# Uneven pacing of the adjacency builds in pass 1, and a deeper ring of one-hots

### What does this kernel compute?

```python
x = layernorm(x + L0(x, edge_index, weight, attn_l, attn_r))   # attention, needs rows src/dst of the first n edges
x = layernorm(x + L1(x, W, edge_index))                        # segment_sum(norm * (x @ W)[src], dst)
x = layernorm(x + L2(x, edge_index, edge_weight, W1, b1, W2, b2))   # two weighted layers with relu
x = layernorm(x + L3(x, W, edge_index))                        # segment_sum over src of val * (x @ W.T)[dst]
```

### What does the change do?

The number of chunks for a block's build is no longer the same for all: `pace()` gives each block a share of the chunks from 28 to 768 by fixed weights (17.3 for a weighted block, 13.8 for a block of `D1`, 12.9 for the others), which comes to 17.4, 13.9 and 13.0 chunks. A block's permutation is spread over 9 chunks where it was 12. The one-hots `M` of pass 1 are written four chunks ahead of their use where it was one, in a ring of seven tiles where it was four; the tiles take the room of a filler that nothing reads. The wait of a pair one-hot for the last reader of its buffer names that reader alone.

```diff
-PITCH, PERM = 15, 12
+PERM, FIRST_PAIR, LAST_PAIR = 9, 28, 6
+NM1, HOT_AHEAD = 7, 4
-FILL_C = 254
+FILL_C = 1
-def pairs_from(i):
-    return PITCH * (i + 1) + PERM + 4
+def pace():
+    work = [17.3 if b >= NBW else 13.8 if b in D1 else 12.9 for b in BORDER]
+    scale = (chunks_of(1) - FIRST_PAIR - LAST_PAIR) / sum(work)
+    return [FIRST_PAIR + sum(work[:i]) * scale for i in range(NBK + 1)]
+PACE = pace()
 def spread_units():
-    first = [pairs_from(BORDER.index(b)) for b in D1]
-    room = min(y - x for x, y in zip(first, first[1:])) - PITCH - 24
-    return [[x + PITCH + 4 + u * room // NBK for u in range(NBK)] for x in first]
+    first, last = ([PACE[BORDER.index(b) + n] for b in D1] for n in (0, 1))
+    room = min(y - x for x, y in zip(last, first[1:])) - 24
+    return [[int(x + 4 + u * room / NBK) for u in range(NBK)] for x in last]
...
-        k = PITCH * i
-        S_.append((max(k - 2, 0), ("dup", i)))
-        V_ += [(k, ("cellhot", i)), (k + 7, ("pick", i)), (k + 8, ("pack", i)), (k + 9, ("over", i)), (k + 10, ("less", i)),
-               (k + 11, ("slots", i)), (k + PITCH - 1, ("load", i))]
-        T_ += [(k + 1, ("totals", i)), (k + 4, ("rank", i))]
-        S_.append((k + 2, ("totals", i)))
-        k += PITCH
+        k = int(PACE[i])
+        S_.append((max(k - 30, 0), ("dup", i)))
+        V_ += [(k - 28, ("cellhot", i)), (k - 21, ("pick", i)), (k - 20, ("pack", i)), (k - 19, ("over", i)), (k - 18, ("less", i)),
+               (k - 17, ("slots", i)), (k - 15, ("load", i))]
+        T_ += [(k - 27, ("totals", i)), (k - 24, ("rank", i))]
+        S_.append((k - 26, ("totals", i)))
         for c in range(NC):
-            V_.append((k - 1 + c * PERM // NC, ("place", i, c)))
-            T_.append((k + c * PERM // NC, ("permute", i, c)))
-        S_.append((k + PERM + 1, ("cells", i)))
-        k = pairs_from(i)
+            V_.append((k - 14 + c * PERM // NC, ("place", i, c)))
+            T_.append((k - 13 + c * PERM // NC, ("permute", i, c)))
+        S_.append((k - 3, ("cells", i)))
         for j in range(NPOS):
-            at_ = k + j * PITCH // NPOS
+            at_ = int(PACE[i] + j * (PACE[i + 1] - PACE[i]) / NPOS)
...
+        M_more = [sb(f"M{i}", [P, P]) for i in range(NM, NM1)]
-        M = [tiles(onehots)(f"M{i}", [P, P]) for i in range(NM)]
+        M = [tiles(onehots)(f"M{i}", [P, P]) for i in range(NM)] + M_more
...
-                w.wait_ge(s_mm, m - NM + 1)
+                w.wait_ge(s_mm, m - (NM1 if p == 1 else NM) + 1)
...
-                        w.wait_ge(s_pc, batch_end(before))
-                        if BORDER[before // NBT] in D1:
-                            w.wait_ge(s_cc, ...)
-                        if BORDER[before // NBT] >= NBW:
-                            w.wait_ge(s_wg, ...)
+                        j_ = before // NBT
+                        if BORDER[j_] in D1:
+                            w.wait_ge(s_cc, ...)
+                        elif BORDER[j_] >= NBW:
+                            w.wait_ge(s_wg, ...)
+                        else:
+                            w.wait_ge(s_pc, batch_end(before))
...
-                onehot(p, 0)
-                end = chunks_of(p)
+                end, ahead = chunks_of(p), HOT_AHEAD if p == 1 else 1
+                for k in range(ahead):
+                    onehot(p, k)
                 for k in range(end):
-                    if k + 1 < end:
-                        onehot(p, k + 1)
+                    if k + ahead < end:
+                        onehot(p, k + ahead)
```

More of the change, by code:

```diff
@@ L357, in build_steps @@
             T_.append((k, ("unit1", d, u)))
-    V_.append((PITCH * NBK + NC, ("bad",)))
+    V_.append((int(PACE[NBK - 1]), ("bad",)))
     return by_due(V_), by_due(S_), by_due(T_)
@@ L1351, in onehot @@
                 b, c = block_of(p, k), k % NC
-                w.wait_ge(s_mm, m - NM + 1)
+                w.wait_ge(s_mm, m - (NM1 if p == 1 else NM) + 1)
                 if p == 1:
-                    ins = e.tensor_scalar(M[m % NM][:, :], iot[:, :], dlo[:, b, c:c + 1], None, ALU.is_equal)
+                    ins = e.tensor_scalar(M[m % NM1][:, :], iot[:, :], dlo[:, b, c:c + 1], None, ALU.is_equal)
                 else:
@@ L1461, in behind_ @@
                         before = n_ - NB
-                        w.wait_ge(s_pc, batch_end(before))
-                        if BORDER[before // NBT] in D1:
-                            w.wait_ge(s_cc, batch_end(before) - NPOS * (before // NBT - counted_before(before // NBT)))
-                        if BORDER[before // NBT] >= NBW:
-                            w.wait_ge(s_wg, batch_end(before) - NPOS * (before // NBT - weighed_before(before // NBT)))
+                        j_ = before // NBT
+                        if BORDER[j_] in D1:
+                            w.wait_ge(s_cc, batch_end(before) - NPOS * (j_ - counted_before(j_)))
+                        elif BORDER[j_] >= NBW:
+                            w.wait_ge(s_wg, batch_end(before) - NPOS * (j_ - weighed_before(j_)))
+                        else:
+                            w.wait_ge(s_pc, batch_end(before))
                     done(e.tensor_tensor(doh[n_ % NB][:, :, 0:g], irepD[:, :, 0:g], value(1, P), ALU.is_equal), ("doh", n_))
@@ L2132, in aggregate @@
                         w.wait_ge(s_g[slot], arrived)
-                        e.matmul(ps, M[m % NM][:, :], G[slot][:, 0:D + 1], start=c == 0, stop=c == NC - 1).then_inc(s_mm, 1)
+                        e.matmul(ps, M[m % NM1][:, :], G[slot][:, 0:D + 1], start=c == 0, stop=c == NC - 1).then_inc(s_mm, 1)
                     else:
```

### What did one profiled run look like?

The page is one execution under the profiler, slowest core; times in us unless marked ns, Lnnn a source line. Parts: engine busy times, 40 slices in busy tenths (PEclk is TensorE's granted clock), DMA queues, the critical chain, the costliest instruction groups (busy, mean ns, idle before and its releaser), DMA issues.

```text
span 3339.7 us, 60052 instructions
## 1 busy us (share of the span) xinstructions
PE 3139.7 (94%) x19102; PEld 2590.9 (78%) x19102; DVE 2290.8 (69%) x8981; ACT 1808.4 (54%) x4835; POOL 1929.5 (58%) x1934
## 2 busy tenths in 40 slices
PE   6788999999999997889999999899999998999998
PEld 5666778777878776578888888688888886888887
DVE  6657898988898997667777777566666664233333
ACT  3555878878877876534444444344444453323232
POOL 6727676766676675577777777577777771000000
PEclk8888999999999999999999999899999999999999
DMA  6246777877777777766666666776767666444443
GB/s 199 76 176 189 233 232 243 254 223 244 237 232 241 252 224 254 235 207 204 203 208 204 201 204 193 238 214 209 216 208 217 209 201 229 155 147 142 161 167 117
DMA packets 336458, 684.53 MB, mean 205 GB/s; under 512 B 61414, under 2 KB 185132, under 8 KB 335242
## 3 DMA queue, kind: packets, MB, share of 16 engines
q1 hardware_dynamic: 243498, 430.56, 38.2%
q0 software_dynamic: 90704, 248.22, 26.4%
q10 hardware_dynamic: 1936, 1.84, 0.2%
HBM read 489.58 MB, written 190.82 MB: 204 GB/s over the span
## 4 chain that ended last, share of the span: by engine, by line
PE 77%; DVE 9%; DMA 6%; ACT 4%; issue 2%; POOL 1%; SPq 1%; ACTq 0%; DVEq 0%
PE PS L2087 26%; PE PS L2164 14%; PE PS L2133 7%; PE PS L2135 7%; PE PS L2065 4%; PE PS L2041 3%; PE PS L2014 3%; PE PS L1882 2%; PE PS L1883 2%; DMA G<-T,idx 2%; PE PS L2058 2%; DVE soh L1469 2%; PE PS L2101 1%; DVE S L1453 1%; POOL G L2196 1%
## 5 line engine op out<-in xcount | busy, mean ns | idle before, releaser
L2235 POOL DMA_INDIRECT G<-T,idx x1782 | 1805.2, 1013 | 742.7 <-PE PS L2133 238.9
L2087 PE MATMUL PS<-H,aw 128*128 128x256 f32 x4116 | 1056.8, 382 | 6.3 <-DMA aw<-AW 6.3
L1710 ACT ACTIVATE R<-G,wD 128x256 fp32r<-128x256 f32 x1008 | 511.5, 508 | 686.9 <-PE PS L2135 603.9
L2087 PEld LDWEIGHTS PS<-H,aw 128*128 128x128 f32 x4116 | 774.2, 192 | 119.7 <-issue 6.7
L1363 DVE SCALAR_TENSOR_TENSOR R<-G,wD,R 128x256 fp32r<-128x256 f32 x1008 | 488.6, 485 | 373.2 <-ACT R L1710 370.1
L2135 PE MATMUL PS<-R,Mr 128*128 128x512 f32 x1008 | 586.6, 583 | 26.3 <-DVE R L1363 24.5
L2133 PE MATMUL PS<-G,M 128*128 128x257 f32 x1548 | 501.7, 408 | 33.3 <-DMA G<-T,idx 20.4
L2164 PE MATMUL PS<-HH,cr 128*128 128x512 f32 x2205 | 501.5, 389 | 2.0 <-DVE cr L1547 2.0
L2164 PEld LDWEIGHTS PS<-HH,cr 128*128 128x128 f32 x2205 | 413.5, 188 | 89.9 <-DVE cr L1547 4.2
L1768 ACT CAST atp<-PS 128x512 bf16<-128x512 f32 x588 | 341.7, 582 | 116.9 <-PE PS L2014 87.5
L2133 PEld LDWEIGHTS PS<-G,M 128*128 128x128 f32 x1548 | 262.9, 195 | 74.3 <-DVE M L1354 16.0
(11 more groups left out here) (252 smaller groups left out, 4260.9 us busy)
## 6 DMA issues: line engine op xcount, KB each, us to landing
aw<-AW SPq DMA_DIRECT2D x294, 448.0 KB, 3.6
AT<-atp SPq DMA_DIRECT2D x539, 128.0 KB
br<-AT SPq DMA_DIRECT2D x77, 896.0 KB, 4.8
AW<-awp SPq DMA_DIRECT2D x264, 256.0 KB
G<-T,idx POOLq DMA_INDIRECT x1782
AT<-atf SPq DMA_DIRECT2D x49, 256.0 KB
T<-tst SPq DMA_DIRECT2D x96, 128.0 KB
H<-T SPq DMA_DIRECT2D x12, 896.0 KB, 10.9
```

The lines of the kernel that those rows point to most:

```text
L1710: e.activation(R[m % NR][:, 0:D], G[slot][:, 0:D], ACT.Copy, scale=wD[:, k // NC, k % NC:k % NC + 1]).then_inc(s_rw, 1)
L2087: ins = e.matmul(ps, aw[n_ % NAW][:, s_ % 7, :], H[:, s_, :], start=s_ == 0, stop=s_ == NBK - 1)
L2235: e.indirect_dma_start(G[slot][:, 0:D], None, TAB[p][0:N, :], bass.IndirectOffsetOnAxis(ap=idx[:, block_of(p, k), k % NC:k % NC + 1], axis ...
```

### How long did it take before?

| what | value |
|---|---|
| time, median of 3 runs | 3348.28 us (3342.3 to 3353.15) |
| the profiled execution: time, span | 3341.5 us, 3339.7 us |
| granted TensorE clock, mean | 0.977 |
| PE, PEld busy over the span | 94%, 78% |
| DVE, ACT, POOL busy over the span | 69%, 54%, 58% |
| pass 1 | about 300 to 1404 us of the span |

### What happened to the run time?

Run time went down by 0.53%.

| | before | after |
|---|---|---|
| time, median of 9 runs | 3348.34 us (3342.3 to 3355.79) | 3329.89 us (3323.2 to 3339.43) |
| ratio, 95% interval | | 0.9947 (0.9931 to 0.9963) |
| span of the profiled execution | 3339.7 us | 3323.4 us |

The account below looks back on a forecast made before the run. TensorE (weighted stretches) and VectorE (unweighted) bound pass 1 by turns. Moving chunks was about neutral; steadier buffers and ready one-hots were to save about a quarter of 55 us idle, 14 us: 3334 us, range 3306 to 3358.

Parts of the forecast that it names:

- some 55 us of TensorE's idle time: Pass 1: the most that perfect overlap could give back, about 50 us in the 1000 us stretch, some 55 in the pass.
- the quarter of the idle time: Pass 1: the summed gain, about a quarter of the 55 us of idle time, 14 us.
- the wait that was to give most of it: Pass 1, TensorE's wait for one-hots M: one-hots ready when VectorE is late save most of 11.0 us.
- the part that was taken as neutral: Pass 1: about 34 us of TensorE's work moves from unweighted stretches into weighted ones; that alone is about neutral.
- Its way to the slower side: Weighted stretches grow by 34 us, unweighted shrink by some 21: about 3361 us; chance 0.22 of slower by over 0.3%.
- one-hots in store help: Pass 1: one-hots standing ready when VectorE is late save most of the 11.0 us for M, part of the 19.5.

### Why was the prediction right on the time and wrong on its cause?

**The main cause: the uneven shares carry the gain.** A build is the work on one block's adjacency; it hangs on so many chunks of pass 1, 15 for every block before. Of the 49 blocks 22 are weighted, six are the `D1` blocks, and 21 are neither. With all of the change but the one-hots the kernel took 3329.71 us (ratio to the kernel before 0.9955), with all of it 3329.89 (0.9947). With the one-hots alone it took 3345.01 us (1.0005), with the new dates alone 3344.57 (0.9997). With everything but the shares, on an equal pitch of 15.0 chunks, it took 3342.81 us (0.9981, interval 0.9962 to 1.0). So of the 18 us the shares carry some 11 (0.9981 to 0.9947; the two intervals, down to 0.9962 and up to 0.9963, just touch), and the rest, not clearly told from nothing, belongs to the dates, the one-hots and the changed wait together. The kernel with the equal pitch also ends its builds five chunks earlier, which no run tells apart from the shares, and how much of the gain is due to the pattern of dates that the shares bring with them stays open (below).

**How they do it, as far as it is shown: in the change unweighted builds gave up chunks at a high price per chunk, and weighted builds took them at a low one.** The table has the mean length of a build over the 41 in the middle of pass 1 (19 weighted, 6 `D1`, 16 others), from the start of the gathered product at which its first pair step falls due to that of the next (read from the traces' order of instructions, one execution each), with the chunks of a build in brackets:

| | weighted | `D1` | others |
|---|---|---|---|
| before | 26.95 us (15) | 19.90 us (15) | 18.75 us (15) |
| all of the change, equal pitch of 15.0 | 26.85 us (15) | 19.94 us (15) | 18.75 us (15) |
| all of the change, equal pitch of 15.1 | 27.04 us (15.1) | 21.44 us (15.1) | 19.44 us (15.1) |
| half of the proportion | 27.81 us (16.3) | 20.97 us (14.5) | 18.20 us (14.1) |
| the change | 27.67 us (17.4) | 21.32 us (13.9) | 17.27 us (13.0) |
| more than the proportion | 29.38 us (19.0) | 20.47 us (12.2) | 15.91 us (11.8) |

An unweighted build gets 1.48 us shorter for 2 chunks, 0.74 us per chunk; a weighted one 0.72 us longer for 2.43 chunks, 0.30 us per chunk. With all of the change but the one-hots the lengths are nearly the same (27.73, 21.28 and 17.34 us). Idle time takes up a part of the weighted builds' chunks: over the 19 of them TensorE was idle for 28.8 us before and for 21.4 after, 0.4 us less in each; in the 44th build, a weighted one, it was busy for 26.76 of 27.8 us before and for 28.2 of 28.2 after. The six `D1` builds grow by 1.4 us each, though they too have fewer chunks; why was not tried.

Two things limit this account. First, it prices only a part of the gain. By these means all 49 builds together save some 7 us (22 x 0.72 + 6 x 1.42 - 21 x 1.48), and the chunks that went from ahead of the first pair step and from behind the last build save 5.9, while pass 1 got 21.4 us shorter. Most of what is missing lies in the last seven builds, which took 10.7 us less: the three weighted ones among them took 91.6 us where they took 95.7, shorter with more chunks, and not longer. The granted TensorE clock over these seven builds was 0.94 of full speed before and 0.97 after, which is worth at most some 5 us (an estimate: 0.06 of 168.9 us against 0.03 of 158.2 us); but with 19.0 chunks for a weighted build they took 158.0 us at 0.95 as well. Second, half of the proportion has the prices the other way round: 0.86 us longer for 1.27 chunks in a weighted build, 0.68 us per chunk, and 0.55 us shorter for 0.94 chunks in an unweighted one, 0.59 us per chunk. That kernel took 3346.1 us, no less than the kernel before.

**Right: where the change acts and how much it gives.** The prediction put the gain in pass 1 and asked for 14 of some 55 us of TensorE's idle time there: 3334 us. Pass 1 fell from 1170.1 to 1148.7 us and the time to 3329.9 us. That 14 and 18 us lie so close is luck: the quarter of the idle time was not worked out from a wait, the wait that was to give most of it gave nothing, and the part that was taken as neutral gave the gain. Nor did much idle time go: over pass 1 TensorE was idle for 86.3 us before and 82.4 after (the 55 us leave out the stretch from the pass's start at 234 to 300 us), and what fell was its busy time, from 1083.8 to 1066.3 us for the same products (ends of products are modelled, so the split is rough). Against the kernel with the equal pitch of 15.0 both fell about alike, idle time from 92.9 us and busy time from 1075.7, as this row of its windows view has it, with its pass 1 in 1168.5 us:

```profile
234.00:1402.50 1168.50, 1075.65 (x9068) 851.92 (x9069) 1008.26 (x4915) 886.44 (x2959) 791.65 (x772) 0.98 0.75 236
```

**Wrong: that the uneven pace is about neutral.** The prediction moved 0.63 us of TensorE's work per chunk into the weighted builds, where TensorE is the fuller engine, and took what leaves the unweighted ones as about its equal. Its way to the slower side had 0.63 us of growth against perhaps 0.4 us saved on VectorE. Both terms were mis-sized for these shares: 0.30 us of growth and 0.74 us saved. The price of 0.63 us, the busy time of a chunk's product, was a price for a stretch without idle time, and the weighted builds had some left. From 17.4 to 19.0 chunks a weighted build grows by 1.71 us, about 1.07 us per chunk, and the kernel with those shares took 3332.86 us, no better than the change. So the way that was named to the slower side, weighted stretches that grow by all that is moved into them, is real in the last step, and nearly so (0.68 us) with half of the proportion; only the change itself escapes it.

**Wrong: that one-hots in store help.** The prediction gave most of 11.0 us to them. The wait did vanish: ahead of the gathered products TensorE's idle time that ended with a one-hot `M` fell from 18.2 to 4.4 us with the one-hots alone. But the idle time that ended with gathered rows rose from 20.4 to 50.5 us, and the time stayed. A wait that is removed from a chain that is held up elsewhere turns into the next wait. In the kernel with all of the change but the one-hots the waits for `M` were 24.3 us, more than before, and it was as fast as with them.

**What stays open.** The uneven shares were worth 38 us (3367.84 to 3329.89) when the equal pitch was 15.1 chunks, and 13 us when it was 15.0. The pitch is a cause of its own (below), and a larger one than the shares. The shares of the change and of the two other proportions differ in it too: 13.0 chunks is a whole number, 17.4 and 13.9 are not. How much of the gain, of the length of the `D1` builds, or of the time with half of the proportion is due to the pattern of dates rather than to the shares can't be told from these runs; uneven shares in whole numbers, which would tell, were not tried.

### What carries over to other kernels?

Where a fixed background job is hung on the steps of a loop and its pieces differ in work, give each piece steps in proportion to its work; then measure the gain per kind of piece, as the change in that piece's length per step moved: here a step cost between 0.30 and 1.07 us in the weighted pieces, where its busy time was 0.63, and no single price held from one set of shares to the next. Before deepening a buffer for a wait that the profile shows, ask what the waiting engine would wait for next: here a wait of 18.2 us fell to 4.4 and the time did not move. When a schedule is parametrised anew, compare it with the old one at settings where both should agree, since rounding of dates alone can cost more than the change brings.

### What did the runs show that was not expected?

- A pitch of 15.1 chunks per build in place of 15.0 costs 25 us (3367.84 against 3342.81 us, all else the same but the end of the last build, five chunks later); with the one-hots one ahead, or with the payload products a chunk later, the pitch of 15.1 cost about as much (3363.76 and 3368.15 us). Dates are rounded down to chunks, so that with 15.0 every build has the same pattern of steps, and with 15.1 it shifts from build to build. VectorE's waits for the weighted products grew from 46.0 to 62.5 us and TensorE's for ScalarE's copies out from 11.2 to 20.4. The loss lies mainly in the builds without weighted pairs (20 of 23.6 us over the 41 builds in the middle). Which steps must not fall together was not tried.
- TensorE's busy time can fall without the time. A block's permutation consists of 18 products of `OHP` and `S`; spread over 9 chunks in place of 12 there are two of them behind every chunk, where every second chunk had one. The 882 products of the pass take 207 ns each in both kernels, but with what overlaps counted once they kept TensorE busy for 136.9 us before (first row) and 112.8 with the new dates alone (second row). Over all products its busy time in pass 1 fell by 7 us (1083.8 to 1076.5), and that kernel took 3344.57 us (ratio 0.9997):

```profile
L2002 PE MATMUL PS<-OHP,S 128*128 128x130 bf16 (+1 forms) x882 | 136.9, 207 | 6.7 <-DVE S L1453 6.6
```

```profile
L2002 PE MATMUL PS<-OHP,S 128*128 128x130 bf16 (+1 forms) x882 | 112.8, 207 | 2.6 <-DVE S L1453 2.4
```

- Some 100 us before the end of pass 1 both kernels lose about 12 us at one place, which the change does not touch: issuing five large loads of `H` takes SyncE's queue 9.83 us before and 10.76 after, and ScalarE waits for the store of `atp` behind them, with a longest wait of 14.0 us before and 11.6 us after. The first two rows are of the kernel before, from the timeline and the waits view (there the last column is the longest wait), the last two of the kernel after:

```profile
1288.56 9.83 SPq L2253 DMA_DIRECT2D H<-T  x5
...
ACT atp L1768 <- DMA AT<-atp: 23.6, 15, 14.0
```

```profile
1281.34 10.76 SPq L2261 DMA_DIRECT2D H<-T  x5
...
ACT atp L1776 <- DMA AT<-atp: 29.2, 19, 11.6
```
